# The gate of the middle batches: one broadcast row sum on TensorE and four summed passes on VectorE

## The edit

In the three middle gates, VectorE splits `gate_acc` into a rounded part and a rest (slot 0), TensorE multiplies a 128x128 matrix of ones with each (slot 2), so every partition gets the 256 summed columns, and VectorE makes each logit in one pass over them, relu, times a row of gate_w2, with a running sum (slot 1 of its own order). ScalarE's relu copies of these gates go away. The rows of gate_w2 are loaded element by element into one partition and doubled over the partitions by seven transfers among the slots of the first batch, in the space of `values_end`. `gate_h` and `zeros` now lie in other buffers' space; GpSimd copies `ones` once into a rounded matrix. The last batch keeps its old gate.

```diff
-    C_SLOT = dict(gate=1, logits=2, gates=3, comb=3, ...
+    C_SLOT = dict(gate_split=0, gate=2, gate_scores=1, logits=2, gates=3, comb=3, ...
...
+                with nc.allow_non_contiguous_dma(reason="a small matrix, element by element into one row"):
+                    for g in range(NG):
+                        sp.dma_start(gate_w2_rows[0:1, g], L2_gate_w2[:, g:g + 1].rearrange("(o d) g -> o (d g)", o=1)).then_inc(gate_row_in, 16)
...
+                    if first and 2 <= h < 2 + GATE_COPIES:
+                        done = h - 2
+                        if done:
+                            sp.wait_ge(gate_rows_in, 16 * done)
+                        else:
+                            sp.wait_ge(gate_row_in, 16 * NG)
+                        sp.dma_start(gate_w2_rows[1 << done:2 << done], gate_w2_rows[0:1 << done]).then_inc(gate_rows_in, 16)
...
+            def gate_row():
+                mm(ps_side[:, 0, 0:D], ones_r[:], gate_acc_hi[:], start=True, stop=False)
+                return mm(ps_side[:, 0, 0:D], ones_r[:], gate_acc_lo[:], start=False, stop=True)
...
                 if slot == C_SLOT["gate"]:
                     pe.wait_ge(a_dve.sem, a_dve.at(i + 1, "x2T0"))
-                    pe.wait_ge(gate_sum.sem, gate_sum.at(i, "g3k1"))
-                    gate_columns(False).then_inc(c_pe.sem, 1)
-                if slot == C_SLOT["logits"]:
-                    pe.wait_ge(c_act.sem, c_act.at(i, "gate_h"))
-                    gate_logits().then_inc(c_pe.sem, 1)
+                    pe.wait_ge(att_w_ready, 1)
+                    pe.wait_ge(c_dve.sem, c_dve.at(i, "gate_lo"))
+                    gate_row().then_inc(c_pe.sem, 1)
...
-                if slot == C_SLOT["gate"]:
-                    gate_hidden(c_pe, c_act, i)
                 if slot == C_SLOT["logits"]:
                     act.wait_ge(c_dve.sem, c_dve.at(i, "gate_max"))
-                    fn(gate_e[:], ps_side[:, 1, 0:NG], ACT.Exp, bias=neg_gmax[:], accum_out=gate_den[:]).then_inc(c_act.sem, 1)
+                    fn(gate_e[:], gate_logits[:], ACT.Exp, bias=neg_gmax[:], accum_out=gate_den[:]).then_inc(c_act.sem, 1)
...
-                if slot == C_SLOT["logits"]:
+                if slot == C_SLOT["gate_split"]:
+                    dve.wait_ge(gate_sum.sem, gate_sum.at(i, "g3k1"))
+                    v.tensor_copy(gate_acc_hi[:], gate_acc[:]).then_inc(c_dve.sem, 1)
+                    here("gate_hi")
+                    v.tensor_tensor(gate_acc_lo[:], gate_acc[:], f32(gate_acc_hi[:]), ALU.subtract).then_inc(c_dve.sem, 1)
+                if slot == C_SLOT["gate_scores"]:
+                    if i == 0:
+                        dve.wait_ge(gate_rows_in, 16 * GATE_COPIES)
+                    dve.wait_ge(c_pe.sem, c_pe.at(i, "gate_row"))
+                    for g in range(NG):
+                        last = v.scalar_tensor_tensor(out=prob[:].rearrange("p f (g d) -> p (f g) d", d=D)[:, g], in0=ps_side[:, 0, 0:D], scalar=0.0, in1=gate_w2_rows[:, g],
+                                                      op0=ALU.max, op1=ALU.mult, accum_out=gate_logits[:, g:g + 1])
+                    last.then_inc(c_dve.sem, 1)
                     gate_chain(1, i, False)
...
-            v.memset(zeros[:], 0.0).then_inc(zeros_ready, 1)
+            v.memset(edge_diag[:], 0.0).then_inc(zeros_ready, 1)
...
-            v.memset(edge_diag[:], 0.0)
...
             pool.wait_ge(small_in, 80)
+            pool.wait_ge(zeros_ready, 2)
+            g.tensor_copy(ones_r[:], ones[:])
```

More of the change, by code:

```diff
@@ L64, in cond_resid_program @@
     GATE_SUM = {23: 0, 27: 1, 38: 2}
-    C_SLOT = dict(gate=1, logits=2, gates=3, comb=3, x3_split=7, rows=8, mask=9, val=10, att=10, scores=12, prefix=13, suffix=14,
+    C_SLOT = dict(gate_split=0, gate=2, gate_scores=1, logits=2, gates=3, comb=3, x3_split=7, rows=8, mask=9, val=10, att=10, scores=12, prefix=13, suffix=14,
                   max=15, edge=16, exp=17, split=18, tsum=19, out=21)
@@ L97, in sem, with f32 @@
             return ctx.enter_context(nc.semaphore(name))
+        def f32(ap):
+            return ap.bitcast(F32)
         ident = sb("ident", [P, P])
         ones = sb("ones", [P, P])
+        ones_r = sb("ones_r", [P, P], F32R)
         rel_sign = sb("rel_sign", [P, P], BF16)
@@ L109, in cond_resid_program @@
         jcol = sb("jcol", [P, 2, R])
-        zeros = sb("zeros", [P, S], BF16)
         half_pow = sb("half_pow", [P, R])
@@ L184, in cond_resid_program @@
         gate_acc = sb("gate_acc", [P, D])
-        gate_h = sb("gate_h", [P, KD, P])
+        gate_acc_hi = sb("gate_acc_hi", [P, D], F32R)
+        gate_acc_lo = sb("gate_acc_lo", [P, D], F32R)
+        gate_logits = sb("gate_logits", [P, NG])
+        gate_h = subj_w[:, :, 0:P]
         neg_gmax = sb("neg_gmax", [P, 1])
@@ L215, in cond_resid_program @@
         values_end = sb("values_end", [P, R, VW])
+        zeros = edge_diag[:, 0:S // 2].bitcast(BF16)
+        gate_w2_rows = values_end[:, 0:NG, 0:D]
+        GATE_COPIES = P.bit_length() - 1
+        assert NG <= R
         wgt = sb("wgt", [P, 2, S])
@@ L233, in cond_resid_program @@
         types_in, small_in, gate_in = sem("types_in"), sem("small_in"), sem("gate_in")
+        gate_row_in, gate_rows_in = sem("gate_row_in"), sem("gate_rows_in")
         x0_in = [sem("x0_in0"), sem("x0_in1")]
@@ L262, in cond_resid_program @@
         gate_sum = Steps(sem("gate_added"), "g0k0 g0k1 g1k0 g1k1 g2k0 g2k1 g3k0 g3k1")
-        c_pe = Steps(sem("c_pe"), "gate_h logits rows0 rows1 att score_row tsum out0 out1 out2 out3")
-        c_act = Steps(sem("c_act"), "gate_h gate_exp x3hi0 x3hi1 rows0 rows1 att_below att edge wgt exp tsum_hi")
-        c_dve = Steps(sem("c_dve"), "gate_max gate_rec gates comb00 comb10 comb01 comb11 comb02 comb12 comb03 comb13 x3lo0 x3lo1 mask "
+        c_pe = Steps(sem("c_pe"), "gate_row rows0 rows1 att score_row tsum out0 out1 out2 out3")
+        c_act = Steps(sem("c_act"), "gate_exp x3hi0 x3hi1 rows0 rows1 att_below att edge wgt exp tsum_hi")
+        c_dve = Steps(sem("c_dve"), "gate_hi gate_lo gate_scores gate_max gate_rec gates comb00 comb10 comb01 comb11 comb02 comb12 comb03 comb13 x3lo0 x3lo1 mask "
                                     "val_hi val_lo att_sum att_hi att_lo diag score_col prefix max1 suffix tops top below sel own bias max2 edge_hi edge_lo arg "
@@ L277, in cond_resid_program @@
         block = ctx.enter_context(nc.Block())
-        def f32(ap):
-            return ap.bitcast(F32)
         def c_steps(i, final):
@@ L643, in keep_warm, with gate_columns, gate_scores @@
                     mm(bank, zeros[:, 0:P], zeros[:], start=True, stop=True)
-            def gate_columns(with_last):
+            def gate_row():
+                mm(ps_side[:, 0, 0:D], ones_r[:], gate_acc_hi[:], start=True, stop=False)
+                return mm(ps_side[:, 0, 0:D], ones_r[:], gate_acc_lo[:], start=False, stop=True)
+            def gate_columns():
                 for o in range(KD):
                     cols, dst = slice(o * P, (o + 1) * P), ps_side[:, 0, o:o + 1]
[L649 to L653, removed]
+                    mm(dst, gate_acc[:, cols], ones[:, 0:1], start=(o == 0), stop=False, skip_group_check=True)
+                    for k in range(KD):
+                        last = mm(dst, gate_w1[:, GATE_OF[NG - 1] * KD + k, cols], netT[:, NG - 1, k, 0:1],
+                                  start=False, stop=(k == KD - 1), skip_group_check=True)
                 return last
-            def gate_logits():
+            def gate_scores():
                 for o in range(KD):
@@ L733, in last_gates @@
                     pe.wait_ge(e_act.sem, e_act.at(0, "last0"))
-                    gate_columns(True).then_inc(e_pe.sem, 1)
+                    gate_columns().then_inc(e_pe.sem, 1)
                 if slot == END_GATE + 1:
                     pe.wait_ge(e_act.sem, e_act.at(0, "gate_h"))
-                    gate_logits().then_inc(e_pe.sem, 1)
+                    gate_scores().then_inc(e_pe.sem, 1)
             def last_attention():
@@ L961, in tile_sums_copy, with gate_hidden @@
                 fn(dst, tsum_bank(final), ACT.Copy).then_inc(act_s.sem, 1)
-            def gate_hidden(pe_s, act_s, n):
-                act.wait_ge(pe_s.sem, pe_s.at(n, "gate_h"))
+            def gate_hidden():
+                act.wait_ge(e_pe.sem, e_pe.at(0, "gate_h"))
                 for o in range(KD):
                     last = fn(gate_h[:, o], ps_side[:, 0, o:o + 1].to_broadcast([P, P]), ACT.Relu)
-                last.then_inc(act_s.sem, 1)
+                last.then_inc(e_act.sem, 1)
             def gated(n):
@@ L980, in last_gates @@
                     fn(netT[:, NG - 1, :, 0:HS], ps_net[:, GROUP_BANKS[NG - 1][0]].rearrange("p (k s) -> p k s", k=KD), ACT.Copy).then_inc(e_act.sem, 1)
-                    gate_hidden(e_pe, e_act, 0)
+                    gate_hidden()
                 if slot == END_GATE:
@@ L1246, in gate_chain @@
                 if part == 1:
```

(7 more changed lines are left out.)

## The program it belongs to

```python
# per batch; s0..s2 shared nets, expert_out a mix of two experts, each relu(x @ wi) @ wo
gi = concatenate([expert_out[:, 0], s0[:, 0], s1[:, 0], s2[:, 0]], axis=-1)     # 4 x 256 numbers of row 0
g = softmax(relu(gi @ gate_w1) @ gate_w2, axis=-1)                              # gate_w1 1024x256, gate_w2 256x4
out = expert_out * g[0] + s0 * g[1] + s1 * g[2] + s2 * g[3]
```

## Baseline

| what | value |
|---|---|
| median of three runs | 516.01 us |
| the profiled execution: its own time, its span | 517.88 us, 516.1 us |
| TensorE matmuls busy | 506.9 us (98%) x2432 |
| VectorE, ScalarE, GpSimd busy | 319.7 us (62%), 261.0 us (51%), 232.6 us (45%) |
| chain that ended last | PE 94%, DVE 3%, DMA 1% |
| one hid_lo pass (L1725) | 690 ns, x160 |
| one matmul 128x256 of rounded parts alone (L633 at 20.77 us) | 0.28 us |
| narrow matmuls of the gate (L649, L658) | x16 each, 4 a gate, medians 250 and 252 ns |
| granted TensorE clock in 137 to 150 us | 1.00 |

### One profiled run, no edit

One profiled execution on the slowest core, in us unless ns is written; L12 is line 12 of the kernel. 1 busy time (PEld: TensorE's weight loads), 2 busy tenths in 40 slices (PEclk: granted clock), 3 DMA queues, 4 the chain that ended last, 5 costly groups with the idle time before them and its releaser, 6 DMA issues.

```text
span 516.1 us, 6949 instructions
## 1 busy us (share of the span) xinstructions
PE 506.9 (98%) x2432; PEld 418.9 (81%) x2432; DVE 319.7 (62%) x592; ACT 261.0 (51%) x498; POOL 232.6 (45%) x198
## 2 busy tenths in 40 slices
PE   7999999999999999999999999999999999999996
PEld 3788888888888788888888788888888878888984
DVE  4687224784666764776558685478456686444377
ACT  3565554443457563534446655454445756444234
POOL 1755455445344454443534445444535445655022
PEclk9999999999999999999999999999999999999998
DMA  5724433222224322422222443422222222340002
GB/s 180 221 85 134 108 135 105 83 81 83 83 81 133 102 83 81 124 82 84 80 87 98 138 139 101 123 83 81 83 81 83 81 83 82 100 137 9 1 1 81
DMA packets 44554, 49.30 MB, mean 96 GB/s; under 512 B 7396, under 2 KB 34280, under 8 KB 44520
## 3 DMA queue, kind: packets, MB, share of 16 engines
q1 hardware_dynamic: 42632, 46.77, 28.2%
q10 hardware_dynamic: 1888, 2.10, 1.2%
HBM read 46.76 MB, written 2.10 MB: 95 GB/s over the span
## 4 chain that ended last, share of the span: by engine, by line
PE 94%; DVE 3%; DMA 1%; SPq 1%; issue 0%; ACT 0%; POOL 0%; DVEq 0%; POOLq 0%
PE ps_hid L797 14%; PE ps_hid L802 14%; PE ps_hid L798 14%; PE ps_net L854 14%; PE ps_net L855 13%; PE ps_net L859 13%; PE ps_net L826 2%; DMA w2b<-in_L_cond_W_dram 1%; PE ps_side L552 1%; PE ps_net L622 1%; PE ps_side L476 1%; PE ps_side L480 1%; PE ps_side L475 1%; PE ps_side L486 1%; PE ps_side L489 1%; PE ps_side L528 1%
## 5 line engine op out<-in xcount | busy, mean ns | idle before, releaser
L1725 DVE SCALAR_TENSOR_TENSOR hid_lo<-ps_hid,hid_hi 128x512 fp32r<-128x512 f32 x160 | 110.3, 690 | 162.3 <-ACT hid_hi L1065 161.5
L1815 POOL TENSOR_TENSOR wi_lo<-raw_wi,wi_hi 128x512 fp32r<-128x512 f32 x78 | 104.2, 1336 | 222.7 <-ACT wo_hi L1044 121.5
L1065 ACT ACTIVATE hid_hi<-ps_hid 128x512 fp32r<-128x512 f32 x160 | 95.4, 597 | 205.9 <-PE ps_hid L802 205.3
L797 PE MATMUL ps_hid<-x2T_hi,wi_lo 128*128 128x512 f32 (+1 forms) x332 | 125.6, 380 | 0.0
L798 PE MATMUL ps_hid<-x2T_hi,wi_hi 128*128 128x512 f32 (+1 forms) x332 | 125.2, 379 | 0.0
L854 PE MATMUL ps_net<-hid_hi,wo_hi 128*128 128x512 f32 x304 | 120.7, 397 | 0.0
L855 PE MATMUL ps_net<-hid_hi,wo_lo 128*128 128x512 f32 x304 | 118.6, 390 | 0.0
L1816 POOL TENSOR_TENSOR wo_lo<-raw_wo,wo_hi 128x512 fp32r<-128x512 f32 x78 | 101.4, 1300 | 0.0
L802 PE MATMUL ps_hid<-x2T_lo,wi_hi 128*128 128x512 f32 (+1 forms) x332 | 99.0, 379 | 0.0
L859 PE MATMUL ps_net<-hid_lo,wo_hi 128*128 128x512 f32 x304 | 93.7, 389 | 0.0
L798 PEld LDWEIGHTS ps_hid<-x2T_hi,wi_hi 128*128 128x128 f32 x332 | 62.5, 188 | 11.8
(11 more groups left out here) (313 smaller groups left out, 493.6 us busy)
## 6 DMA issues: line engine op xcount, KB each, us to landing
raw_wi<-in_L_cond_share_wi_dram SPq DMA_DIRECT2D x23, 512.0 KB, 3.7
raw_wo<-in_L_cond_share_wo_dram SPq DMA_DIRECT2D x23, 512.0 KB, 4.7
raw_wi<-in_L_cond_expert_wi_dram SPq DMA_DIRECT2D x16, 512.0 KB, 3.7
raw_wo<-in_L_cond_expert_wo_dram SPq DMA_DIRECT2D x16, 512.0 KB, 4.7
x_rows<-in_x_dram SPq DMA_DIRECT2D x3, 512.0 KB, 5.9
out_dram<-out_rows SPq DMA_DIRECT2D x5, 256.0 KB, 5.7
gate_w<-in_L_cond_gate_w_dram SPq DMA_DIRECT2D x1, 1024.0 KB, 5.9
subj_w<-in_L_cond_weight_dram SPq DMA_DIRECT2D x3, 256.0 KB, 2.7
```

Of the source, the lines that this page charges most:

```text
L797: mm(dst, wi_lo[:, w, k, c], x2T_hi[:, k, rows], start=(k == 0), stop=False)
L1065: fn(hid_hi[:, ring(b, q)], ps_hid[:, ring(b, q)], ACT.Relu).then_inc(hid_hi_ready, 1)
L1725: v.scalar_tensor_tensor(out=hid_lo[:, ring(b, q)], in0=ps_hid[:, ring(b, q)], scalar=0.0, in1=f32(hid_hi[:, ring(b, q)]), op0=ALU.max, op ...
L1815: g.tensor_tensor(wi_lo[:, w], raw_wi[:, half % 2, :, c], f32(wi_hi[:, w]), ALU.subtract)
```

## A guess before measuring

TensorE, 98% busy, was taken to bound the kernel: each gate loses 0.94 us and adds some 0.3, gaining 0.64 to 0.70, three about 2.0, so 516.0 - 2.0 = 514.0 us, range 513.2 to 515.4.

## Timing with the edit

The kernel needs nearly the same time, 0.48% less.

The changed kernel took 514.17 us (median of six runs, 513.93 to 515.41), the kernel before 515.98 us beside it (515.94 to 516.66). The ratio is 0.9952 with an interval of 0.9934 to 0.9971, that is 1.5 to 3.4 us less. The profiled execution took 514.52 us, its span is 512.6 us.

The account below looks back on a forecast made before the run.

Parts of the forecast that it names:

- TensorE is the limit, and a gate's matmuls are its price: Middle gates on TensorE: narrow groups costing 0.94 us go, two 256-column matmuls at some 0.3 come; 0.64 to 0.70 us gained each.
- The split is ready just in time: VectorE's split done by about 141.0 us, TensorE asking near 141.15; 0.2 us later would cost that much three times.
- The logit passes hide: VectorE's four logit passes, 2.2 us, delay the third hid_lo about 1.5 us, absorbed by 2.41 us idle before 145.70.
- The loads of the first batch cost nothing: First batch: nothing expected from element-wise load and seven copies, as the weights' loads have some microseconds in hand.
- The forecast's rival: First expert's weights held up by tiny packets and a waiting queue; TensorE stalls 3 to 5 us, about 517.5 us; slower 0.04.
- The room that the forecast counted on: First batch: the weights' loads have some microseconds in hand while the element-wise load and seven copies run.

## Afterwards

### Why the prediction was right

**TensorE is the limit, and a gate's matmuls are its price: held.** The kernel is faster because each middle gate now holds TensorE for two matmuls of 256 columns and no longer for eight of one or four columns. The forecast took 0.94 us for these eight out of each gate and put about 0.3 us for the two in. Measured were 0.94 and 0.27 us, so 0.67 us a gate and 2.0 us for three, against 1.81 us between the medians (515.98 and 514.17 us; the ratio's interval is 1.5 to 3.4 us) and 2.01 us between the lowest times (515.94 and 513.93 us). Two runs show that this is the main cause. With the change's loads, copies and shared space in place but the old gate, the kernel took 516.38 us beside 516.36 of the kernel before, and TensorE again needed 6.38 us for the stretch around the gate, where the changed one needs 5.71. With the two matmuls of 256 columns issued five times in each gate, the kernel took 517.20 us; 24 matmuls brought 3.0 us, about the 2.8 that their spacing of 0.12 us gives.

The eight narrow matmuls cost 0.12 us each, which is also the spacing of the matmuls of 256 columns. The distances between their starts show only a part of it. In the kernel before, four of them take the 0.36 us from 139.79 to 140.15, but the matmul of 512 columns behind them keeps its successor waiting 0.33 us, where 0.23 is usual, and with what is lost after it the four cost 0.49 us. Weight loads and matmuls of that place:

```profile
139.57 0.64 PEld L649 LDWEIGHTS ps_side<-ones,gate_acc 128*128 128x128 f32 x4
140.15 0.49 PE L797 MATMUL ps_hid<-x2T_hi,wi_lo 128*128 128x512 f32 x1
140.48 0.40 PE L798 MATMUL ps_hid<-x2T_hi,wi_hi 128*128 128x512 f32 x1
```

In the trace each narrow matmul has a weight load of its own, of 128 columns, recorded at 0.19 us; from the second on, these loads start 0.11 us apart. The Trainium skill, in "TensorE: Matmul & The Clock Gate", section "LDWEIGHTS (loading the stationary operand)", puts a weight load's time as its columns over 1.2 GHz, which for 128 columns is an estimate of 107 ns by that page. The trace agrees with it in the spacing of the loads, 0.11 us, and not in the recorded length of one. No run changed the weight loads, so that they set the price of a narrow matmul is argued and not shown. It had no part in the forecast, which read the price from the starts in the timeline.

**The split is ready just in time: right in its outcome, mis-sized.** The forecast priced the two passes that split the sums like the gate's summing passes, 1.08 us, and left TensorE a margin of 0.15 us (0.06 by its own rows, 140.01 + 1.08 = 141.09 us). Measured were a cast of 0.29 us and a subtraction of 0.43, done 0.75 us after the cast began, and the margin was 139.84 - 139.37 = 0.47 us. That it was wide comes from the mis-sized passes, so the forecast had some luck here. It also priced a split 0.2 us late at 0.2 us a gate, though its own margin would have taken a part of that. Whether a late split would be paid three times over is not shown: no run delayed it.

**The logit passes hide: held, with their size overestimated.** Forecast were 2.2 us for VectorE's four logit passes and 1.5 us of delay for the hid_lo pass behind them; the four took 1.47 us and that hid_lo started 1.2 us after the hid_hi it waits for had ended (140.70 to 141.92). TensorE waited for neither. The softmax came 0.6 us later against its slot, where under 1 us was forecast. With the four passes made twice, hid_lo came another 1.45 us later, and TensorE's stretch stayed 5.71 us: there was room for twice the work, with 0.35 us of VectorE's idle time left before its next such pass.

**The loads of the first batch cost nothing: held, but they did hold up the next weights.** With the element-wise loads and the seven copies in place but the old gate, the ratio to the kernel before was 0.9999 (0.9990 to 1.0009). The forecast's rival was that they delay the first expert's weights until TensorE stalls for 3 to 5 us. The delay came, and the stall did not. In the kernel before, the queue waited for GpSimd's second split of weights and issued the expert's load 0.17 us after it. In the kernel after, the same split ended at 18.63 + 1.27 = 19.90 us, and the load was issued at 22.49 us, 2.4 us later than with the old distance. The queue's timeline and GpSimd's, kernel before and kernel after:

```profile
19.89 1.27 POOL L1816 TENSOR_TENSOR wo_lo<-raw_wo,wo_hi 128x512 fp32r<-128x512 f32 x1
21.33 0.39 SPq L422 DMA_DIRECT2D raw_wi<-in_L_cond_expert_wi_dram  x1
```

```profile
15.72 2.53 SPq L418 DMA_DIRECT2D values_end<-in_L_cond_gate_w_dram  x4
18.29 0.60 SPq L419 DMA_DIRECT2D gate_w<-in_L_cond_gate_w_dram  x1
18.63 1.27 POOL L1849 TENSOR_TENSOR wo_lo<-raw_wo,wo_hi 128x512 fp32r<-128x512 f32 x1
22.49 0.39 SPq L433 DMA_DIRECT2D raw_wi<-in_L_cond_expert_wi_dram  x1
```

The four element-wise loads take 2.53 us of the queue. Behind them it issues one more load and then reads the batch's type number from memory, which ends near 22.3 us here and ended near 19.0 us in the kernel before. The expert's two loads landed at 26.8 and 28.2 us, and ScalarE first needs both at 29.82: 1.6 us in hand, where the kernel before had 4.4 (26.7 against 31.13 us). The room that the forecast counted on was there, and more than half of it was used.

**What the forecast did not have.** It compared with 516.0 us as if that were one number. The start of the program comes in two kinds, 1.2 us apart. Both traces of the kernel before have the late kind, and of four traces with the changed start three have the early kind and one the late. The two traces to be compared happened to have one kind each: their spans differ by 3.5 us, of which 1.3 lie in the start. The medians suffer less from this than the two traces: in 19 of 26 runs of the kernel before the span was 514.1 to 514.8 us, where its two late traces have 515.9 and 516.1, so most of its runs seem to start early as well.

### What to carry to other kernels

On an engine that never waits, price a group of instructions by how much longer it makes the stretch around it, not by its columns, its durations or its starts alone: here eight matmuls of one to four columns cost 0.94 us, as much as eight of 256, so one pass over a wide row can replace several narrow ones if another engine has time for the rest. Before adding work to that other engine, look for the nearest idle time in its timeline behind the place; that, and not its share of busy time, says how much delay is taken up. Loads that are put into a queue can delay the one behind them, here by 2.4 us, so look at how long before its first use that one lands. When the spans of two traces differ by more than the edited stretch does, compare the same instruction early in both, and look at the kernel before a second time.

### What the runs showed of the hardware

The first 24 us come in two kinds, and six traces fall into them without exception. The columns are times in us: how long eight transposes of x that start at 4.1 to 4.3 us kept TensorE, the issue of the first shared weights' load, the time that the load of beta took to land, the start of the first wide matmul of the loop, and the execution's own time.

| kernel | transposes | weights issued | beta landed after | first wide matmul | own time |
|---|---|---|---|---|---|
| before | 1.35 | 5.54 | 5.1 | 23.55 | 517.88 |
| before, second profile | 1.27 | 5.45 | 4.9 | 23.41 | 517.75 |
| changed, the pair of 256 columns five times | 1.22 | 5.54 | 5.0 | 23.50 | 518.77 |
| changed start, old gate | 1.91 | 6.24 | 2.2 | 22.26 | 516.62 |
| changed | 1.91 | 6.24 | 2.3 | 22.24 | 514.52 |
| changed, logit passes made twice | 1.91 | 6.24 | 2.4 | 22.33 | 514.68 |

ScalarE's first use of beta in the kernel before, and in the kernel after; timelines:

```profile
10.53 1.56 ACT L1114 ACTIVATE xbT<-ps_side,beta 128x256 f32<-128x256 f32 x4 [2.36 <-DMA beta<-in_L_cond_beta_dram]
```

```profile
8.10 1.54 ACT L1132 ACTIVATE xbT<-ps_side,beta 128x256 f32<-128x256 f32 x4
```

Where the transposes are done earlier, ScalarE issues two loads of 512 KB 0.7 us earlier, and the 1 KB of beta, issued at about the same time on another queue, lands 2.5 to 2.9 us later; ScalarE waits for it, and the loop starts 1.2 us later. That the large loads hold up the small one is read from these orders of events; no run moved either load.

The transposes are long where TensorE speeds up late. Its timeline in the kernel before, and in the kernel after:

```profile
4.14 1.35 PE L497 MATMUL ps_side<-ident,x_rows 128*128 128x128 f32 x8
6.56 1.05 PE L596 MATMUL ps_hid<-x1T,w 128*64 128x256 f32 x4 [1.06 <-DMA w<-in_L_cond_W_dram]
```

```profile
4.28 1.91 PE L515 MATMUL ps_side<-ident,x_rows 128*128 128x128 f32 x8
6.12 1.50 PE L614 MATMUL ps_hid<-x1T,w 128*64 128x256 f32 x4
```

In the kernel before, the transposes start 0.21 us apart up to 4.78 us and 0.11 us apart from there on. In the kernel after, all eight are 0.21 us apart, the first two matmuls of 256 columns behind them last 0.48 and 0.42 us to the next start, and only from 7.0 us on is that 0.22 us, as it is in the kernel before. That is about the ratio of TensorE's two levels, 1.2 and 2.4 GHz, although the granted clock of this stretch reads 1.00 in all six traces. The rise comes by 4.8 us in the three traces of the late kind and at 7.0 us in the three of the early kind: the traces in which TensorE is slow for longer reach the loop sooner. In all six it had run the same seven matmuls of 512 columns before, from 1.18 or 1.32 us on; why the rise comes at two different times was not found.
